# One gather of 4 KB runs for a step of paged attention, in place of four gathers of 1 KB rows

## What was changed

A page's 32 tokens of one key head lie in HBM one behind the other, 1 KB each (key and value). The gather before takes single tokens: instruction k brings tokens 128k to 128k+127, one to a partition. After the change one gather brings to each partition a run of 4 neighbouring tokens (4 KB), so that partition p holds tokens 4p to 4p+3, in the same buffer and the same place as before. Eight partitions share a page, and the first rows of the runs are worked out from the page table at the start, by a chain of small GpSimd operations in place of one. The keys stand in another order in the scores, so the key numbers that the mask is made of are copied in that order once on VectorE, ahead of the first mask. The bytes moved and all matmuls are the same.

```diff
@@ -34,6 +34,7 @@
 NK = L + P
 HALF = NK // 2
 ADAPTERS, RANK = 8, 16
+RUNS = PSIZE // KT
 STEPS = HK * NB
 QW = REP * P
 KVW = 2 * P
@@ -137,9 +138,11 @@
 
         rope = sb("rope", [P, 4, NB, P])
         mask = sb("mask", [P, NB, NK], BF16)
-        page_row = sb("page_row", [P, NB, KT])
+        page_row = sb("page_row", [P, NB])
+        page_step = sb("page_step", [P, NB, KT - 1])
+        from_run = sb("from_run", [P, KT - 1])
         head_row = sb("head_row", [P, 1])
-        rows_now = sb("rows_now", [P, 2, KT], I32)
+        rows_now = sb("rows_now", [P, 2], I32)
         kv_raw = sb("kv_raw", [P, 2, KT + 1, KVW])
         kt_hi = sb("kt_hi", [P, NK], F32R)
         kt_lo = sb("kt_lo", [P, NK], F32R)
@@ -158,6 +161,8 @@
         ot_hi = sb("ot_hi", [P, QW], F32R)
         ot_lo = sb("ot_lo", [P, QW], F32R)
         eps = sb("eps", [P, 1])
+        key_order_at = sb("key_order", [P, L])
+        key_order = key_order_at[:]
 
         squares = sb("squares", [P, 2, REP + 1])
         log_var = sb("log_var", [P, 2, REP + 1])
...
@@ -224,7 +229,7 @@
 
         def gather_count(s):
 
-            return 16 * KT * (s.at // 2 + 1)
+            return 16 * (s.at // 2 + 1)
 
         def weight_piece(piece):
@@ -773,10 +778,17 @@
 
             def mask_keys(batches):
 
-                dve.wait_ge(const_loaded, 16)
+                if 0 in batches:
+                    dve.wait_ge(const_loaded, 16)
+                    for k in range(KT):
+                        last = nc.vector.tensor_copy(
+                            key_order[:, k * P:(k + 1) * P].rearrange("p (a c d) -> p a c d", a=P // PSIZE, d=RUNS),
+                            const[:, C_KEY:C_KEY + L].rearrange("p (c a d k) -> p k a c d", k=KT, a=P // PSIZE, d=RUNS)[:, k])
+                    last.then_inc(keys_ordered, 1)
+                dve.wait_ge(keys_ordered, 1)
                 for b in batches:
                     length = meta_f[:, M_LEN + b:M_LEN + b + 1]
-                    last = nc.vector.tensor_scalar(mask[:, b, 0:L], const[:, C_KEY:C_KEY + L], length, MASKED,
+                    last = nc.vector.tensor_scalar(mask[:, b, 0:L], key_order, length, MASKED,
                                                    ALU.is_ge, ALU.mult)
                 last.then_inc(mask_ready, 1)
@@ -887,17 +899,17 @@
                 pool.wait_ge(v_split, (s - 2).count(1, 1))
                 if s.batch == 0:
                     pool.wait_ge(head_row_ready, s.at // NB)
-                nc.gpsimd.tensor_scalar(rows_now[:, s.slot, :], page_row[:, s.batch, :], head_row[:, 0:1], None,
-                                        ALU.add).then_inc(rows_now_ready, 1)
+                nc.gpsimd.tensor_scalar(rows_now[:, s.slot:s.slot + 1], page_row[:, s.batch:s.batch + 1], head_row[:, 0:1],
+                                        None, ALU.add).then_inc(rows_now_ready, 1)
                 pool.wait_ge(rows_now_ready, s.count(1, 1))
-                for k in range(KT):
-                    nc.gpsimd.indirect_dma_start(
-                        out=kv_raw[:, s.slot, k, :], out_offset=None, in_=kv,
-                        in_offset=bass.IndirectOffsetOnAxis(ap=rows_now[:, s.slot, k:k + 1], axis=0),
-                    ).then_inc(gathered[s.slot], 16)
+                nc.gpsimd.indirect_dma_start(
+                    out=kv_raw[:, s.slot, 0:KT, :].rearrange("p k n -> p (k n)"), out_offset=None,
+                    in_=kv.rearrange("(r k) n -> r (k n)", k=KT),
+                    in_offset=bass.IndirectOffsetOnAxis(ap=rows_now[:, s.slot:s.slot + 1], axis=0),
+                ).then_inc(gathered[s.slot], 16)
                 if s.batch == NB - 1:
 
-                    nc.gpsimd.tensor_scalar(head_row[:], head_row[:], float(PSIZE), None, ALU.add).then_inc(head_row_ready, 1)
+                    nc.gpsimd.tensor_scalar(head_row[:], head_row[:], float(RUNS), None, ALU.add).then_inc(head_row_ready, 1)
 
             def split_values(s):
                 pool.wait_ge(v_copied, s.count(1, 1))
@@ -934,9 +946,22 @@
             pool.wait_ge(meta_ready, 1)
             pool.wait_ge(columns_loaded, 16)
             nc.gpsimd.memset(head_row[:], 0.0)
-            nc.gpsimd.tensor_scalar(page_row[:].rearrange("p b k -> p (b k)"), meta_f[:, M_PAGE:M_PAGE + NB * KT],
-                                    float(HK * PSIZE), const[:, C_ROW:C_ROW + 1], ALU.mult, ALU.add).then_inc(rows_ready, 1)
+            pages = meta_f[:, M_PAGE:M_PAGE + NB * KT].rearrange("p (b k) -> p b k", k=KT)
+            for k in range(KT - 1):
+                nc.gpsimd.tensor_scalar(from_run[:, k:k + 1], const[:, C_ROW:C_ROW + 1], float(RUNS * (k + 1)), None, ALU.is_ge)
+            nc.gpsimd.tensor_tensor(page_step[:], pages[:, :, 1:KT], pages[:, :, 0:KT - 1], ALU.subtract).then_inc(rows_ready, 1)
             pool.wait_ge(rows_ready, 1)
+            nc.gpsimd.tensor_scalar(page_step[:], page_step[:], float(HK * RUNS), -float(RUNS), ALU.mult,
+                                    ALU.add).then_inc(rows_ready, 1)
+            nc.gpsimd.tensor_scalar(page_row[:], pages[:, :, 0], float(HK * RUNS), const[:, C_ROW:C_ROW + 1], ALU.mult,
+                                    ALU.add).then_inc(rows_ready, 1)
+            pool.wait_ge(rows_ready, 3)
+            nc.gpsimd.tensor_tensor(page_step[:], page_step[:], from_run[:].unsqueeze(1).broadcast_to([P, NB, KT - 1]),
+                                    ALU.mult).then_inc(rows_ready, 1)
+            for k in range(KT - 1):
+                pool.wait_ge(rows_ready, k + 4)
+                nc.gpsimd.tensor_tensor(page_row[:], page_row[:], page_step[:, :, k], ALU.add).then_inc(rows_ready, 1)
+            pool.wait_ge(rows_ready, KT + 3)
             gather(Step(0))
             nc.gpsimd.memset(mask[:, :, L:NK], 0.0).then_inc(mask_ready, 1)
```

More of the change, by code:

```diff
@@ L181, in program @@
         proj_ps = ps("proj_ps", [P, 512])
-        columns_loaded, const_loaded = sem("columns_loaded"), sem("const_loaded")
+        columns_loaded, const_loaded, keys_ordered = sem("columns_loaded"), sem("const_loaded"), sem("keys_ordered")
         meta_loaded, norm_loaded = sem("meta_loaded"), sem("norm_loaded")
```

## The computation

```python
x = x + einsum('bnr,bor->bno', einsum('bni,bri->bnr', x, B[adapter]), A[adapter])
q, k, v = x @ Wq.T, x @ Wk.T, x @ Wv.T               # 32, 8 and 8 heads
q, k = rope(rmsnorm(q) * q_norm_w, pos), rope(rmsnorm(k) * k_norm_w, pos)
kc, vc = k_cache[block_table], v_cache[block_table]  # PAGES=64, PSIZE=32, NPP=16
k_all, v_all = concat(kc, k), concat(vc, v)          # 512 cached + 128 new
scores = q @ k_all.T * SCALE
scores = where(cached key number < cache_seqlens, or key is new; else -1e30)
x = x + (softmax(scores) @ v_all).reshape(b, s, 4096) @ Wo.T
```

## The kernel as it stood

| what | value |
|---|---|
| time, median of 3 runs | 1176.55 us (1175.88 to 1177.28) |
| the profiled execution, its own time | 1174.22 us |
| its span in the profile | 1172.2 us |
| TensorE matmul (PE) busy | 1126.8 us, 96% |
| VectorE (DVE) busy | 944.6 us, 81% |
| GpSimd (POOL) busy | 811.0 us, 69% |
| ScalarE (ACT) busy | 751.9 us, 64% |
| gathers (line 894), on GpSimd | 256, 250.2 us busy, mean 977 ns |
| mean busy share of the DMA engines | 15.9% for the two data queues |

### Its profile

How to read it: one execution, slowest core, us unless ns; L and a number is a source line. 1 busy time by engine, 2 the same in 40 slices (tenths; PEclk the granted TensorE clock), 3 DMA queues, 4 the chain that set the end, 5 groups by cost and what they waited for, 6 DMA issues and landing times.

```text
span 1172.2 us, 20550 instructions
## 1 busy us (share of the span) xinstructions
PE 1126.8 (96%) x6720; PEld 992.1 (85%) x6720; DVE 944.6 (81%) x2676; ACT 751.9 (64%) x2144; POOL 811.0 (69%) x948
## 2 busy tenths in 40 slices
PE   4789999999999999999999999999999999999997
PEld 1578988888888898889888898888988889888886
DVE  8787787877878778787888878787787877878774
ACT  3366676666766666666766667675676666666663
POOL 7477676766867767676776677676687666767651
PEclk9899999999999999999999999999999999999999
DMA  5121101121212111120120211112021211111100
GB/s 197 45 83 37 37 23 69 37 77 32 73 33 77 37 37 55 37 86 23 37 72 22 88 37 53 39 45 78 23 73 38 72 37 36 56 36 46 46 28 27
DMA packets 18697, 61.08 MB, mean 52 GB/s; under 512 B 4896, under 2 KB 5536, under 8 KB 16672
## 3 DMA queue, kind: packets, MB, share of 16 engines
q0 software_dynamic: 12288, 33.57, 9.5%
q1 hardware_dynamic: 6304, 26.21, 6.3%
HBM read 57.67 MB, written 2.10 MB: 51 GB/s over the span
## 4 chain that ended last, share of the span: by engine, by line
PE 84%; POOL 6%; DVE 4%; issue 2%; ACT 1%; POOLq 0%; ACTq 0%
PE score_ps L364 16%; PE proj_ps L292 12%; PE proj_ps L294 12%; PE proj_ps L293 12%; PE turn_ps L378 10%; PE o_ps L292 6%; PE o_ps L293 6%; PE o_ps L294 6%; PE turn_ps L354 2%; PE score_ps L340 2%; POOL kv_raw L894 2%; DVE wqkv_lo L249 1%; POOL probs L931 1%; POOL v_lo L909 1%; DVE pt_lo L683 1%
## 5 line engine op out<-in xcount | busy, mean ns | idle before, releaser
L894 POOL DMA_INDIRECT kv_raw<-kv,rows_now x256 | 250.2, 977 | 83.3 <-issue 62.0
L523 ACT ACTIVATE probs<-probs,row_bias,inv_rms 128x640 f32<-128x640 f32 x256 | 235.2, 919 | 85.5 <-DVE row_bias L700 85.5
L518 ACT ACTIVATE pt_hi<-turn_ps 128x512 fp32r<-128x512 f32 x320 | 188.4, 590 | 153.2 <-PE turn_ps L378 153.2
L931 POOL TENSOR_SCALAR probs<-probs,row_inv 128x640 f32<-128x640 f32 x256 | 206.8, 812 | 92.1 <-DVE row_inv L705 91.8
L683 DVE TENSOR_TENSOR pt_lo<-turn_ps,pt_hi 128x512 fp32r<-128x512 f32 x320 | 217.9, 685 | 57.5 <-ACT pt_hi L518 54.8
L693 DVE CUSTOM_DVE_ANT_0 probs<-score_ps,mask 128x640 f32<-128x640 f32 x256 | 209.0, 816 | 9.2 <-PE score_ps L364 2.0
L292 PE MATMUL proj_ps<-wqkv_hi,xt_hi 128*128 128x256 f32 (+1 forms) x512 | 178.5, 349 | 13.0 <-DVE xt_lo L790 12.5
L378 PE MATMUL turn_ps<-const,probs 128*128 128x128 f32 x1280 | 181.6, 272 | 1.4 <-POOL probs L931 1.2
L293 PE MATMUL proj_ps<-wqkv_lo,xt_hi 128*128 128x256 f32 (+1 forms) x512 | 172.7, 337 | 0.0
L294 PE MATMUL proj_ps<-wqkv_hi,xt_lo 128*128 128x256 f32 (+1 forms) x512 | 172.6, 337 | 0.0
L378 PEld LDWEIGHTS turn_ps<-const,probs 128*128 128x128 f32 x1280 | 153.4, 141 | 19.6 <-POOL probs L931 1.4
(11 more groups left out here) (102 smaller groups left out, 2396.8 us busy)
## 6 DMA issues: line engine op xcount, KB each, us to landing
w_raw<-w_qkv SPq DMA_DIRECT2D x7, 1536.0 KB, 6.4
w_raw<-w_o SPq DMA_DIRECT2D x8, 1024.0 KB, 5.0
kv_raw<-kv,rows_now POOLq DMA_INDIRECT x256, 2.8
out<-acc SPq DMA_DIRECT2D x8, 256.0 KB, 2.0
probs<-x_t SPq DMA_DIRECT2D x2, 512.0 KB, 4.7
probs<-x_t SPq DMA_DIRECT2D x1, 1024.0 KB, 10.4
w_raw<-w_qkv SPq DMA_DIRECT2D x1, 1024.0 KB, 13.1
w_raw<-w_qkv SPq DMA_DIRECT2D x1, 512.0 KB, 7.1
```

The costliest lines, as they stand in the source:

```text
L518: nc.scalar.activation(pt_hi[:, (s.at + k) % 2, :], turn_ps[:, k % 2, :], ACT.Copy).then_inc(p_hi, 1)
L523: nc.scalar.activation(row, row, ACT.Exp, bias=row_bias[:, s.slot, h:h + 1], scale=inv_rms[:, s.slot, h:h + 1], accum_out=row_sum[:, s.slo ...
L894: nc.gpsimd.indirect_dma_start(out=kv_raw[:, s.slot, k, :], out_offset=None, in_=kv, in_offset=bass.IndirectOffsetOnAxis(ap=rows_now[:, s. ...
L931: nc.gpsimd.tensor_scalar(row, row, row_inv[:, s.slot, h:h + 1], 1.0, ALU.mult, ALU.mult).then_inc(p_scaled, 1)
```

## A guess before measuring

TensorE was taken to bound the kernel: 1176.55 - 3.9 (output projection waits) - 1.0 (earlier tables) + 0.9 (copies) = 1172.6 us, put at 1172.9 as some wait may come back; range 1170.3 to 1176.0.

## Measured

Change in run time: -0.73%.

| | before | after |
|---|---|---|
| time, median of 6 runs | 1176.2 us (1169.7 to 1177.3) | 1166.7 us (1166.4 to 1167.3) |
| ratio | | 0.9927, 95% interval 0.9905 to 0.9949 |
| the profiled execution, its own time | 1174.22 us | 1166.86 us |
| its span | 1172.2 us | 1165.1 us |

The change makes the kernel 0.7% faster: 9.5 us by the medians, 7.4 us between the two profiled executions.

The account below looks back on a forecast made before the run.

Parts of the forecast that it names:

- TensorE bounds, and most of GpSimd's 240 us are worth nothing.: Whole run: TensorE busy 1126.8 of 1172.2 us; dropping three of four gathers frees GpSimd 3.8 us in each of 64 steps.
- The wait of the output projection for GpSimd's low weight, once in a group, goes: 3.9 us.: Second step of a group: six waits, 2.9 us plus 1.0 us of idle, all removed, with nothing expected behind them.
- It counts only where TensorE waits for GpSimd. That is once in a group.: In the steps: freed GpSimd time pays only at the output projection's wait for the low weight, 3.9 us.
- Tables that begin 1.0 us earlier give 1.0 us.: At the start: GpSimd's rope tables, begun at 16.0 not 17.04 us, shorten VectorE's standstill and TensorE's wait by 1.0 us.
- The four reordering copies cost 0.9 us.: At the start, ahead of VectorE's first mask: the copies and their wait delay a chain TensorE waits for by 0.9 us.
- The longer address chain is hidden.: At the start on GpSimd: the longer address work fits in the time the gathers give up.
- The way to a slower kernel, 1179.5 us.: Strided copies at 0.7 us each and sines 1 us late add 3.8 us; six waits stay; slower had chance 0.06.

## Review

### Why the prediction was right and wrong

The main cause of the 0.7% is that GpSimd stands in TensorE's way less, in two places. In the profiled executions the first step begins 5.0 us earlier, since VectorE is no longer shut out of its low-weight subtractions by GpSimd's rope tables (one such subtraction took 11.9 us, the two together 2.8 after). And the steps in which TensorE waited for GpSimd lost 7.6 us of delay: 2.2 in the start-up's third step, 2.3 in the second steps of seven groups, and 1.8 and 1.3 behind two gaps of 2 us between gathers. Against that stand 4.3 us from a slower pace of TensorE in all other steps, and a last store that ended 1.2 us later after its issue. Two runs show both halves. The old kernel with one set of gathers only moved behind the tables, and none taken away, began its first projection 5.6 us earlier (counted from the arrival of its inputs) and took 1.5 us less by the medians, 2.9 by the ratio. With four gathers put back into the new one from step 2 on, it took 1171.6 us, 4.8 us more by the ratios; in its profile 1.6 us of that are a lower clock behind two of the waits.

The forecast was faster, 1172.9 us with a range of 1170.3 to 1176.0. The direction was right; the time, 1166.7, lies under the range. Step by step:

- **TensorE bounds, and most of GpSimd's 240 us are worth nothing.** Right: 165.5 us of GpSimd's busy time went, and 9.5 us of the time.
- **The wait of the output projection for GpSimd's low weight, once in a group, goes: 3.9 us.** Right in mechanism and size. The six regular ones gave 0.33 us each, the seventh 2.15 us with its gap, 4.1 us together, and the view of waits has none after. That nothing stands behind it held too.
- **"It counts only where TensorE waits for GpSimd. That is once in a group."** This step failed by leaving waits out. TensorE also waited 1.0 and 1.8 us for GpSimd's scaled key and summed queries in the start-up, worth 2.2 us in the profiled executions; they stood in the same list, under other names. They can cost more than their length: in the old kernel with the gathers moved, and in the new one with four gathers put back, the same two waits were followed by a granted clock of 0.5, and that step took 2.7 and 1.6 us longer than in the old kernel's profile. And GpSimd's lateness reached TensorE through a third engine: a gap of 2.14 us between gathers made GpSimd late just ahead of a group's border, its and VectorE's halves of the weights' split then met, TensorE waited for VectorE's `acc` and `pt_lo` (0.49 and 0.93 us), and 1.3 us were lost in a step whose waits do not name GpSimd at all. The old kernel with the gathers moved has the same gap and the same long step (19.04 us); the new one with four gathers put back has no gap there and took 17.64.
- **"Tables that begin 1.0 us earlier give 1.0 us."** This is the step that failed most. The tables began 1.24 us earlier, and 5.65 us came of it at the first projection. I took GpSimd's block for a fixed wall and VectorE's standstill for its length. But the block ended 2.4 us later than before, and VectorE was through 5.6 us sooner: nine GpSimd instructions in a row had kept one VectorE subtraction waiting, and now the two engines alternate, 1.7 us for each. The old kernel with the gathers moved shows the same alternation with no work removed. The moment seems to decide: in the old kernel VectorE's first low weight began 0.90 us after the tables, within GpSimd's first instruction; in the new one and in three variants (the gathers moved, memsets ahead of the tables, four gathers put back), which all alternate, it began 1.9 to 2.3 us after, within the second. Two other VectorE operations stood still in the variants, 4.5 us through eight memsets and 5.6 us through four subtractions of GpSimd that stand in a row behind a short addition, and both also began within the first instruction of the row, 0.03 and 0.15 us after its start. That the moment makes the difference is argued from these, not shown: no run shifted it alone, and none brought back the standstill of the subtraction itself.
- **The four reordering copies cost 0.9 us.** Right as a length: VectorE's mask began 0.95 us after its copies did. From the first projection to the first step it is 20.80 us and was 20.18, with different stretches at the lower clock, so that its worth in the time cannot be read off by itself.
- **The longer address chain is hidden.** Right: it ran from 3.68 to 7.12 us, and GpSimd still stood idle for 2.97 us ahead of the tables.
- **Left out: TensorE's pace.** A plain step takes 17.17 us and not 17.09, though no TensorE instruction changed and the granted clock is 1.0 in both; it costs 4.3 us. It goes with the kernel: 17.09 in the old kernel and in the one with moved gathers, 17.17 in the new and in the one with memsets at the start, 17.12 with four gathers put back. Most matmuls of the output projection follow each other 0.234 us apart, where they did at 0.229 to 0.230, and some of the query projection 0.232, where they did at 0.228 (means over the plain steps). The change moves the tiles in SBUF as well as the gathers, and which of them it is stays open.
- **The way to a slower kernel, 1179.5 us.** It did not come. Its sum was off besides: 1176.55 and the 3.8 us that it adds give 1180.4, or 1179.4 with the 1.0 us of the earlier tables kept.

The Trainium skill, "SBUF — State Buffer", "Who interferes with whom", says that a VectorE instruction with two SBUF inputs and a GpSimd instruction that reads SBUF exclude each other for a whole instruction, and that issue order decides who blocks. The trace agrees on who is hit: the subtractions with both inputs in SBUF waited, those that read PSUM beside them took their usual 0.69 us. What one would work out from that rule, one GpSimd instruction of 1.2 to 1.3 us for each wait, holds for VectorE's small operations near 42 us (1.21 us each), and does not hold for the 11.9 us.

The medians differ by 9.5 us and the two profiled executions by 7.4. The old kernel scatters from 1169.7 to 1177.3 us, the new one from 1166.4 to 1167.3. The old one's time goes with its mean granted clock: in 16 more of its runs, seven with 0.993 took 1173.9 to 1174.7 us, as the profiled one with its 0.993 did (1174.2), and eight with 0.990 or 0.991 took 1175.5 to 1177.0. The new one's six runs all have 0.993 or 0.994. The drop of the clock behind the two waits in the start-up's third step, traced in the old kernel with the gathers moved (0.991, 2.7 us), is likely a part of the reason, and the new kernel has no such waits. It need not be all of it: the stretches at 0.5 in the start differ too, 13.7 and 3.4 us in the old kernel's profile, 6.8 and 6.8 in the new one's. No long execution of the old kernel itself was traced.

### What to carry to other kernels

Work taken from an engine off the path pays where it stands ahead of something that the bounding engine needs, so read every name in the list of waits that belongs to that engine, start-up steps too, and then the places where its lateness passes through a third engine. Look at the granted clock behind each wait: a wait can cost more than its length, and in some runs only. Where a VectorE operation is drawn many times its usual length beside a busy GpSimd, do not price it as a fixed wall: break up or shift GpSimd's row of instructions by a microsecond and look again. And compare the length of plain steps of the two kernels, not only the waits: a difference of 0.08 us in 17 took back 4.3 of the 12.7 us gained here.

### What was not expected of the hardware

- One VectorE subtraction with both inputs in SBUF waited 11.9 us, through nine GpSimd instructions in a row that read SBUF; where it came 1 to 1.4 us later in the tables, the same pair of engines takes turns, with both slowed to 1.7 us an instruction (alone 0.69 and 1.3).
- Another VectorE operation, a `tensor_scalar` of 128x512 that makes a mask, took 5.56 us beside four GpSimd subtractions, in place of 0.5.
- Behind waits of 1.0 and 1.8 us, with one transpose between them, TensorE's granted clock fell to 0.5 in two of three profiled kernels that have these waits, for 6.8 and 3.4 us, and 128x512 matmuls followed each other 0.43 us apart in place of 0.23.
- GpSimd memsets, which read nothing, held two VectorE `tensor_scalar` of 128x512 for 4.82 us in place of 0.75, nearly all of it the first one; the old kernel's gathers in the same place did not (0.96 and 0.75 us for the two pairs there).
- An indirect gather costs GpSimd 0.96 us for 1 KB a partition and 1.03 us for 4 KB (medians), so four times the bytes cost it 0.07 us more. Landing takes 4.4 us in place of 2.8.
- Gaps of 1.98 and 2.14 us between gathers came at the same two instructions in the profiled runs of the old kernel and of the one with moved gathers, and one of 1.99 us came in the kernel with four gathers put back; what they are the profile does not say.
